# Ten stages on one core: dense values, stores awaited in the next stage, gates between the pieces of the norms, and x turned ahead of the projection of values

## The chip, the cores and the metric

The kernel runs on one core of a Trainium2 chip. What counts is the device time of one execution in microseconds (us), the median of several runs. The core's engines are named as in the profile: PE (TensorE, the matmuls; PEld is its weight load), DVE (VectorE), ACT (ScalarE), POOL (GpSimd) and SP (SyncE), which here only issues DMAs. Each engine runs its own instructions in order and waits on semaphores for the others.

## The reference

An input x of 8 sequences of 1024 rows of 256 features goes through four blocks, each followed by a layer norm of x + block(x):

```
x = ln(x + attention(x))          # 16 heads of 16 features, full softmax over 1024 keys
x = ln(x + local(x))              # twice: 8 heads of 64, windows of 128 keys and the 128 before,
                                  #   q, k normalised and rotated; then x + gated network:
                                  #   h = ln(shift(x)); a, g = split(h @ w1 + b1); x + (a * gelu(g)) @ w2 + b2
x = ln(x + ttt(x))                # a scan over 64 steps of 16 tokens with weights that are updated on the way
x = ln(x + x @ W.T + b + (x @ V_r) @ C.T)
```

All is float32 in and out. Attention's queries and keys are split into three bf16 parts, whose products stand for the float32 one.

## The kernel before

`model` runs ten stages one after the other, each written as a `Job` with its own block of instructions, its own memory on alternate sides of SBUF, and its own semaphores. In order, with the names' prefixes: `attn_project` (pj), `attn_core` (co), `attn_close` (cl), `window_attn` (wa) and `gated_ffn` (gf) for the first layer, the same two for the second, `ttt_project` (tp), `ttt_scan` (ts), `ttt_close` (tc). Rows go from stage to stage through DRAM.

**A loop** is written per engine as a list of steps with lags and given to `pipelined` (L68): at iteration s the step (f, lag) works on item s - lag, in the order of the list. So the list is the order of that engine's instructions.

**A seam.** Each Job has four parts that another stage runs for it. `constants` loads its weights; the stage before runs it on SP at its own item 1. `clear` sets what has to be zero or one; the stage before runs it on POOL at its start. `first` loads the first inputs; the stage before runs it on SP (pj: on ACT) behind its last stores. Then SP waits until every store of its stage has landed (`stored`), the block ends, `close` (L45) clears the semaphores, and a barrier of all engines follows. The next stage starts behind it.

**pj** (L105) works on 16 chunks of 512 rows: PE multiplies (`project`, 16 matmuls for q and k, 16 for the values), ACT adds the bias, POOL and DVE make the three bf16 parts, DVE adds the values' bias. SP's order per chunk is `load(t)`, `store(t - 1)`: one load of x (512 KB) and then ten stores, six of 256 KB for q and k and four of 256 KB for the values. The value rows are laid out with 16 ones behind each head's 16 features, which later give the sum of probabilities.

**co** (L265) has 32 units, each four heads of one sequence. Its PE works on row scores, column scores and the product with values (`times_v`, L469). SP loads a unit's values, 512 KB, in `load_values` (L355). POOL has nothing to do but the next stage's `clear`.

**cl** (`attn_close`, L622) has 16 chunks: heads are divided by their sums and projected, x added, and normalised.

**wa** has 64 tiles of 128 rows. Its PE list begins `(project_v, 2), (turn_x, 0), (scores((0, 1)), 1)`: `project_v` (L1018) projects the values of the tile two before into `vo_ps`, whose previous content ACT copies to `oT`; `turn_x` (L999) turns the new tile's x. POOL's `norm_p` (L1176) normalises probabilities. On SP the next stage's `constants` stand ahead of the load of tile 2, and they wait in their middle for the next stage's `clear` (`set_`).

**gf** has 16 chunks of 512 rows. PE makes, per chunk, five pairs of tiles a and g (L1453, in two buffers each), a tail of half a pair (L1460), the turn of the next chunk (L1441), and the product with w2 (L1471, L1474). DVE does the gates `hg = (a + bias) * gelu(g)` (L1596, tail L1605), the addition (L1618) and the norm of its input: `measure` (L1574 to L1581), POOL's root, `normalise` (L1587). The second layer's gf also has to do the block's closing layer norm: `measure2` (L1625 to L1631), POOL's `root2`, `norm` (L1637). DVE's list is

```
steps = [(measure, 0), (fold, 0), (gate(range(0, 3)), 1), (normalise, 0), (gate(range(3, MAIN)), 1), (gate_tail, 1), (add, 1)]
if base is not None:
    steps = [(norm, 2)] + steps + [(measure2, 1)]
```

## Time and profile before

| | |
|---|---|
| median of 3 runs | 6099.06 us (6098.57 to 6099.65) |
| the profiled execution | 6097.05 us |
| its span | 6095.3 us |
| PE busy in the span | 5603.0 us (92%) |
| DVE, ACT, POOL busy | 3907.7, 3165.8, 1919.3 us |

The stages in the span: pj from 0 to 206, co from 224 to 1826, cl from 1840 to 1967, wa from 1972 to 2920, gf from 2924 to 3433, wa from 3437 to 4388, gf from 4391 to 4955, tp from 4960 to 5293, ts from 5302 to 5727, tc from 5731 to the end.

All durations are of one execution. A time in the timeline is the start from the span's begin, the number behind it the length of that group. What stands in brackets is the idle time of the engine ahead of the instruction, and what ended it. SPq is SP's issuing of DMAs, not their transfer.

### The profile page before, as it was taken

Reading aid. Unit: us, or ns where it says so; the run is one execution under the profiler, and the core shown is the slowest. Engines: PE = TensorE matmul, PEld = TensorE weight load, DVE = VectorE, ACT = ScalarE, POOL = GpSimd, SP = SyncE. Lnnn points to the kernel's source line nnn. Section 1 sums busy time; section 2 is a strip of 40 time slices with the busy share of each in tenths; the row PEclk is TensorE's granted clock in tenths of the full one; section 3 lists DMA queues with packets and bytes.
Section 4 is the critical chain, followed back from the end, with each engine's and each line's share of the span. In section 5 each row is a group of like instructions: output and inputs, shape, how many; then the busy total and the mean of one; then the engine's idle time right before and its main releaser. Section 6 shows DMA issues by size and latency. Waiting matters only on the chain. (4 is left out here: it accounts for less than half of the span.)

```text
span 6095.3 us, 122427 instructions
## 1 busy us (share of the span) xinstructions
PE 5603.0 (92%) x34096; PEld 3165.7 (52%) x34096; DVE 3907.7 (64%) x9514; ACT 3165.8 (52%) x7351; POOL 1919.3 (31%) x2127
## 2 busy tenths in 40 slices
PE   8799999999987999999999899999999989888677
PEld 4222222222224666666555566666655556666566
DVE  6788888888845666666333466666533334488787
ACT  2177777777772666666211266666511112266566
POOL 2000000000003666666111266666512100066454
PEclk9799999999997999999999999999999999999888
DMA  7855555566526100010211100001221137655332
GB/s 227 179 80 80 79 82 84 84 84 86 80 45 203 30 28 30 29 31 27 81 52 52 38 30 29 29 30 31 62 66 58 55 98 235 217 178 163 112 100 80
DMA packets 537167, 512.49 MB, mean 84 GB/s; under 512 B 79552, under 2 KB 441377, under 8 KB 536993
## 3 DMA queue, kind: packets, MB, share of 16 engines
q1 hardware_dynamic: 536032, 509.08, 34.7%
q10 hardware_dynamic: 960, 1.57, 0.1%
q14 instruction: 125, 1.02, 0.1%
q8 instruction: 50, 0.82, 0.1%
HBM read 332.37 MB, written 176.78 MB: 84 GB/s over the span
## 5 line engine op out<-in xcount | busy, mean ns | idle before, releaser
L553 DVE TENSOR_REDUCE co_neg_max<-co_row_ps 128x1 f32<-128x1024 f32 x1024 | 1219.3, 1217 | 266.8 <-PE co_row_ps L449 264.7
L522 ACT ACTIVATE co_probs<-co_col_ps 128x512 f32<-128x512 f32 x2048 | 1115.1, 599 | 443.6 <-PE co_col_ps L466 381.5
L466 PE MATMUL co_col_ps<-co_q,co_k 99*128 99x512 bf16 x2048 | 711.3, 384 | 29.8 <-ACT co_probs L522 25.8
L1176 POOL TENSOR_TENSOR wa_probs<-wa_probs,wa_recip 128x512 f32<-128x512 f32 x512 | 521.3, 1039 | 466.1 <-DVE wa_recip L1217 466.1
L449 PE MATMUL co_row_ps<-co_k,co_q 96*128 96x512 bf16 x2048 | 635.0, 392 | 25.1 <-DVE co_idb L547 18.2
L1205 DVE CUSTOM_DVE_ANT_0 wa_sim<-wa_s_ps,wa_mask 128x256 f32<-128x256 f32 x1024 | 375.6, 414 | 402.8 <-PE wa_s_ps L1040 383.1
L1101 ACT ACTIVATE wa_probs<-wa_sim,wa_low 128x256 f32<-128x256 f32 x1024 | 510.4, 501 | 193.4 <-DVE wa_low L1205 193.4
L475 PE MATMUL co_o_ps<-co_probs,co_v 128*32 128x512 f32 x4096 | 549.9, 609 | 45.7 <-DVE co_o_sb L578 42.3
L466 PEld LDWEIGHTS co_col_ps<-co_q,co_k 99*128 99x128 bf16 x2048 | 195.9, 97 | 690.4 <-ACT co_probs L522 469.5
L908 POOL MEMSET wa_zero<- 8x256 f32 x2 | 0.6, 301 | 1627.3 <-POOLq L48 1627.3
L1488 ACT ACTIVATE gf_ge<-gf_g_ps,gf_bias 128x512 f32<-128x512 f32 x160 | 109.9, 687 | 763.4 <-PE gf_g_ps L1453 763.4
L1009 PE MATMUL wa_qk_ps<-wa_w,wa_hT 128*128 128x512 f32 x1024 | 479.6, 611 | 1.0 <-ACT wa_hT L1090 1.0
L1159 POOL TENSOR_TENSOR wa_inv<-wa_ssq,wa_power 128x8 f32<-128x8 f32 x256 | 418.8, 1636 | 103.4 <-DVE wa_ssq L1244 89.8
L1121 ACT COPY wa_pT<-wa_p_ps 128x512 f32<-128x512 f32 x512 | 274.9, 589 | 322.3 <-PE wa_p_ps L1054 322.3
L1453 PE MATMUL gf_g_ps<-gf_hT,gf_wg 128*128 128x512 f32 x640 | 322.5, 628 | 29.9 <-DVE gf_hg L1596 28.1
L449 PEld LDWEIGHTS co_row_ps<-co_k,co_q 96*128 96x128 bf16 x2048 | 198.3, 99 | 230.7 <-DVE co_neg_max L553 47.6
L1596 DVE SCALAR_TENSOR_TENSOR gf_hg<-gf_a_ps,gf_bias,gf_ge 128x512 f32<-128x512 f32 x160 | 118.9, 750 | 309.6 <-PE gf_a_ps L1453 308.4
L1453 PE MATMUL gf_a_ps<-gf_hT,gf_wg 128*128 128x512 f32 x640 | 307.1, 603 | 0.0
L1009 PEld LDWEIGHTS wa_qk_ps<-wa_w,wa_hT 128*128 128x128 f32 x1024 | 186.3, 192 | 231.5 <-issue 229.7
L1164 POOL TENSOR_TENSOR wa_unit<-wa_turned,wa_inv 128x512 f32<-128x512 f32 x256 | 266.9, 1043 | 111.3 <-POOL wa_inv L1159 109.5
L1471 PE MATMUL gf_y_ps<-gf_v,gf_hg 128*128 128x256 f32 x1280 | 293.4, 384 | 8.2 <-DVE gf_hg L1605 8.2
L1040 PE MATMUL wa_s_ps<-wa_kT,wa_qT 64*128 64x256 f32 x2048 | 292.3, 404 | 0.5 <-ACT wa_qT L1140 0.5
(238 smaller groups left out, 10007.4 us busy)
## 6 DMA issues: line engine op xcount, KB each, us to landing
co_q<-qk_parts SPq DMA_DIRECT2D x378, 128.0 KB, 9.5
co_k<-qk_parts SPq DMA_DIRECT2D x378, 128.0 KB, 12.3
ts_rc<-rec SPq DMA_DIRECT2D x63, 641.0 KB, 4.2
qk_parts<-pj_split SPq DMA_DIRECT2D x96, 256.0 KB, 2.8
rec<-tp_recs SPq DMA_DIRECT2D x16, 1028.0 KB, 5.4
values<-pj_v SPq DMA_DIRECT2D x64, 256.0 KB, 3.5
co_v<-values SPq DMA_DIRECT2D x32, 512.0 KB, 14.9
wa_xr<-x SPq DMA_DIRECT2D x128, 128.0 KB, 2.0
```

What stands on the lines that cost most here:

```text
L449: mm = pe.matmul(row_ps[u % 2][:, half], q1[p][0:ROWS, h, qt * P:(qt + 1) * P], k1[p][0:ROWS, h, half * CH:(half + 1) * CH], start=True, s ...
L466: pe.matmul(col_ps[pos % 3][:], k2[p][0:K2, h, kt * P:(kt + 1) * P], q2[p][0:K2, h, qc * CH:(qc + 1) * CH], start=True, stop=True).then_in ...
L475: mm = pe.matmul(o_ps[32 * h:32 * h + 32, :], v[p][:, kt, 32 * h:32 * h + 32], probs[m % 4][:, h], start=(kt == 0), stop=(kt == KT - 1))
L522: act.activation(probs[m % 4][:, h], col_ps[place(m, h) % 3][:], ACT.Exp, scale=float(EA) ** -0.5).then_inc(col_read, 1)
L553: ve.tensor_reduce(neg_max[p][:, u:u + 1], row_ps[u % 2][:].rearrange("r a n -> r (a n)"), AXX, ALU.max, negate=True).then_inc(maxed, 1)
L1009: mm = pe.matmul(qk_ps[i][:], hT[p][:, c], w[:, c, i * INNER:(i + 1) * INNER], start=(c == 0), stop=(c == DC - 1))
L1101: act.activation(probs[p][:, h], sim[:, h], ACT.Exp, bias=low[:, h:h + 1], scale=-1.0, accum_out=total[:, h:h + 1]).then_inc(exped, 1)
L1159: pool.tensor_tensor(inv[:, i], ssq[:, i], power[:], ALU.pow).then_inc(inv_done[i], 1)
L1176: pool.tensor_tensor(part, part, recip[:, 2 * g:2 * g + 2].rearrange("r (h e) -> r h e", e=1).to_broadcast([P, 2, 2 * WIN]), ALU.mult).the ...
L1205: ve.tensor_tensor_reduce(out=sim[:, h], in0=s_ps[j][:, g % 2], in1=mask[p][:], scale=-1.0, scalar=3e38, op0=ALU.add, op1=ALU.min, accum_o ...
L1453: mm = pe.matmul(bank[:], wg[:, c, lo:lo + P], hT[p][:, c], start=(c == 0), stop=(c == DC - 1))
L1471: pe.matmul(y_ps[j][:, a], hg[:, m, lo:lo + P], v[:, m], start=(m == 0), stop=False)
```

## The change

1. **Stores awaited later.** `stored` (and co's `recip_out`) are now semaphores that outlive their stage. The waits for a stage's last stores stand in `finish`, which the next stage runs: on SP ahead of the constants of the stage after it, and on POOL ahead of that one's `clear`. `first` is issued ahead of the last stores instead of behind them (pj: three chunks ahead of the end, on SP instead of ACT). 
2. **Clears moved.** wa: at tile 1, behind `norm_p(0)`; gf: at chunk 0; cl: at chunk 0; ts: at step 2. They stood at the stage's start.
3. **Dense values.** pj stores values as they are (one store of 512 KB a chunk, q and k in three of 512 KB), co loads 256 KB a unit and POOL copies them between the ones (`widen`). pj has four buffers of x instead of two; SP's order is still `load(t)`, `store(t - 1)`.
4. **cl** is written out in full, and issues wa's constants in seven parts at chunks 2 to 8 instead of in one piece at chunk 1.
5. **wa**: `turn_x` ahead of `project_v` on PE.
6. **gf**: DVE's pieces of the norms stand one each between two gates; `add` and `root2` have a lag of 2 instead of 1.

The diff, cut to its core:

```diff
@@ Stage, Job
+    def late_sem(self, name):
+        self.late.append(self.nc.alloc_semaphore(f"{self.name}_{name}"))
+        return self.late[-1]
-    def close(self):
+    def close(self, spent):
         self.stack.close()
-        self.nc.clear_and_free_semaphores(self.sems)
+        self.nc.clear_and_free_semaphores(self.sems + spent)
         self.nc.all_engine_barrier()
+    def begin(self, eng):
+        for part in range(self.parts):
+            self.constants(eng, part)
@@ attn_project
-    x = [st.sb(f"x{i}", [P, DC, CH]) for i in range(2)]
+    x = [st.sb(f"x{i}", [P, DC, CH]) for i in range(4)]
-    v = [st.sb(f"v{i}", [P, TPC, HA, 2 * EA]) for i in range(2)]
+    v = [st.sb(f"v{i}", [P, TPC, D]) for i in range(2)]
+    def finish(eng):
+        for p in range(2):
+            eng.wait_ge(stored[p], 64 * NC // 2 + 16)
                 for j in range(3):
-                    for which in range(2):
-                        sp.dma_start(parts[j, which, k].rearrange("m r n -> r m n")[:, :, p * CH:(p + 1) * CH],
-                                     split[p][:, j, 2 * which:2 * which + 2]).then_inc(stored[p], 16)
+                    sp.dma_start(parts[j, batch].rearrange("w m r n -> r (w m) n")[:, :, half * CH:(half + 1) * CH],
+                                 split[half][:, j]).then_inc(stored[half], 16)
                 sp.wait_ge(v_done, t * 2 + 4)
                 sp.sem_inc(passed, 1)
-                for g in range(QUADS):
-                    sp.dma_start(values[k, g].rearrange("(j r) n -> r j n", r=P)[:, p * TPC:(p + 1) * TPC],
-                                 v[p][:, :, 4 * g:4 * g + 4].rearrange("r j h e -> r j (h e)")
-                                 ).then_inc(stored[p], 16)
+                sp.dma_start(values[batch].rearrange("(j r) n -> r j n", r=P)[:, half * TPC:(half + 1) * TPC], v[half][:]
+                             ).then_inc(stored[half], 16)
-                    after.constants(sp)
-            pipelined(sp, NC, [(load, 0), (store, 1), (prepare_next, 0)])
-            for p in range(2):
-                sp.wait_ge(stored[p], 160 * NC // 2 + 16)
+                    after.begin(sp)
+                if isinstance(t, int) and t == NC - 3:
+                    after.first(sp)
+            pipelined(sp, NC, [(load, 0), (store, 1), (prepare_next, 0)], peel=4, unroll=4)
@@ attn_project, ACT
-            after.first(act)
@@ attn_core
+                if static and t == NI - 1:
+                    after.first(sp)
                 store(t, k, 0)
-            after.constants(sp)
+            before.finish(sp)
+            after.begin(sp)
             store(NI - 1, 0, 1)
-            after.first(sp)
             store_recip(NI - 1, 0, 1)
-            for qc in range(2):
-                sp.wait_ge(stored[qc], 64 * NI + 64)
-                sp.wait_ge(recip_out[qc], 16 * NI)
+                if m == 0:
+                    pe.wait_ge(v_done, t + 1)
+            before.finish(pool)
             after.clear(pool)
+            def widen(t, k, p):
+                pool.wait_ge(in2[p], k * 208 + 208)
+                pool.sem_inc(passed, 1)
+                pool.tensor_copy(v[p][:, :, :, 0:EA], dense[p][:].rearrange("r a (h e) -> r a h e", h=4)
+                                 ).then_inc(v_done, 1)
+            pipelined(pool, NI, [(widen, 0)])
@@ attn_close
-                        after.constants(sp)
+                        before.finish(sp)
+            def prepare_next(t, k, p):
+                if 2 <= t < 2 + after.parts:
+                    after.constants(sp, t - 2)
+                if t == NC - 1:
+                    sp.wait_ge(zeros_out, 16)
+                    after.first(sp)
+            pipelined(sp, NC, [(load, 0), (prepare_next, 0), (store, 4)], peel=NC)
@@ window_attn
                 elif t == 1:
-                    after.constants(sp)
+                    before.finish(sp)
+                    after.begin(sp)
-            pipelined(pe, NT, [(project_v, 2), (turn_x, 0), (scores((0, 1)), 1), (project(1), 0), (project(0), 0),
+            pipelined(pe, NT, [(turn_x, 0), (project_v, 2), (scores((0, 1)), 1), (project(1), 0), (project(0), 0),
-            after.clear(pool)
+            def clear_next(t, k, p):
+                if isinstance(t, int) and t == 1:
+                    before.finish(pool)
+                    after.clear(pool)
+            pipelined(pool, NT, [(norm_p(1), 2), (lengths(1), 0), (lengths(0), 0), (norm_p(0), 1), (clear_next, 0)])
@@ gated_ffn, DVE
-            steps = [(measure, 0), (fold, 0), (gate(range(0, 3)), 1), (normalise, 0), (gate(range(3, MAIN)), 1), (gate_tail, 1), (add, 1)]
+            steps = [(gate((0,)), 1), (add, 2), (gate((1,)), 1)]
             if base is not None:
-                steps = [(norm, 2)] + steps + [(measure2, 1)]
+                steps += [(measure2, 2)]
+            steps += [(gate((2,)), 1), (measure, 0), (fold, 0), (gate((3,)), 1), (normalise, 0), (gate((4,)), 1),
+                      (gate_tail, 1)]
+            if base is not None:
+                steps += [(norm, 2)]
             pipelined(ve, NC, steps)
```

How instructions move, at three places. First DVE in the second layer's gf, where the program's end is written out (the gates of its last chunk, and what stands around them). Before, the norm of chunk 14 stands ahead of all seven gates of chunk 15, its addition and moments behind:

```order
L1637 TENSOR_SCALAR gf1_out0<-gf1_res0,gf1_mv20,gf1_rstd20 128x256 x4
L1596 SCALAR_TENSOR_TENSOR gf1_hg<-gf1_a_ps0,gf1_bias,gf1_ge0 128x512
L1596 SCALAR_TENSOR_TENSOR gf1_hg<-gf1_a_ps1,gf1_bias,gf1_ge1 128x512
L1596 SCALAR_TENSOR_TENSOR gf1_hg<-gf1_a_ps0,gf1_bias,gf1_ge0 128x512
L1596 SCALAR_TENSOR_TENSOR gf1_hg<-gf1_a_ps1,gf1_bias,gf1_ge1 128x512
L1596 SCALAR_TENSOR_TENSOR gf1_hg<-gf1_a_ps0,gf1_bias,gf1_ge0 128x512
L1605 SCALAR_TENSOR_TENSOR gf1_hg<-gf1_g_ps1,gf1_bias_t,gf1_ge1 64x256
L1605 SCALAR_TENSOR_TENSOR gf1_hg<-gf1_a_ps1,gf1_bias_t,gf1_ge1 64x256
L1618 TENSOR_TENSOR gf1_res1<-gf1_y_ps0,gf1_xb1 128x512
L1618 TENSOR_TENSOR gf1_res1<-gf1_y_ps1,gf1_xb1 128x512
L1625 BN_STATS gf1_stats2<-gf1_res1 128x6 x4
```

Now, the same engine and place:

```order
L1659 SCALAR_TENSOR_TENSOR gf1_hg<-gf1_a_ps0,gf1_bias,gf1_ge0 128x512
L1681 TENSOR_TENSOR gf1_res0<-gf1_y_ps0,gf1_xb0 128x512
L1681 TENSOR_TENSOR gf1_res0<-gf1_y_ps1,gf1_xb0 128x512
L1659 SCALAR_TENSOR_TENSOR gf1_hg<-gf1_a_ps1,gf1_bias,gf1_ge1 128x512
L1688 BN_STATS gf1_stats2<-gf1_res0 128x6 x4
L1692 BN_AGGR gf1_mv20<-gf1_stats2 128x2 x4
L1694 TENSOR_SCALAR gf1_var20<-gf1_mv20 128x4
L1659 SCALAR_TENSOR_TENSOR gf1_hg<-gf1_a_ps0,gf1_bias,gf1_ge0 128x512
L1659 SCALAR_TENSOR_TENSOR gf1_hg<-gf1_a_ps1,gf1_bias,gf1_ge1 128x512
L1659 SCALAR_TENSOR_TENSOR gf1_hg<-gf1_a_ps0,gf1_bias,gf1_ge0 128x512
```

The addition and the moments of chunk 14 moved one iteration later, to between the gates 0, 1 and 2 of chunk 15; in the loop `measure` and `normalise` fill the two free places behind gates 2 and 3.

Second POOL at the start of the first wa (names gf0 are the next stage's memory). Before:

```order
L1342 MEMSET gf0_zero 8x256
L1343 MEMSET gf0_power 128x4
L1159 TENSOR_TENSOR wa0_inv<-wa0_ssq,wa0_power 128x8 [waits co_stored1]
L1164 TENSOR_TENSOR wa0_unit<-wa0_turned,wa0_inv 128x512 [waits co_passed,co_gathered1]
L1159 TENSOR_TENSOR wa0_inv<-wa0_ssq,wa0_power 128x8 [waits co_stored0]
L1164 TENSOR_TENSOR wa0_unit<-wa0_turned,wa0_inv 128x512 [waits co_recip_out1,co_gathered0]
```

Now (semaphores are printed by the name under which their number was first used):

```order
L1206 TENSOR_TENSOR wa0_inv<-wa0_ssq,wa0_power 128x8 [waits wa0_unit_done0,co_o_read]
L1211 TENSOR_TENSOR wa0_unit<-wa0_turned,wa0_inv 128x512 [waits wa0_qkT_mm0,pj_stored1,co_gathered1]
L1223 TENSOR_TENSOR wa0_probs0<-wa0_probs0,wa0_recip 128x512 [waits wa0_recip_done]
L1223 TENSOR_TENSOR wa0_probs0<-wa0_probs0,wa0_recip 128x512
L1394 MEMSET gf0_zero 8x256 [waits cl_stored1,cl_stored0]
L1395 MEMSET gf0_power 128x4
```

The clears moved behind the lengths of tiles 0 and 1 and the probabilities of tile 0. On SP the load of tile 2 (`wa0_xf0`) stands behind a DMA that waits for them (`pj_x_in0` is gf's `set_` here):

```order
L1412 DMA gf0_idf<-ident 128x128
L1414 DMA gf0_v<-w2 128x5x256 [waits pj_x_in0]
L1415 DMA gf0_v<-w2_tail 128x256
L1417 DMA x2<-gf0_zero 8x256
L953 DMA wa0_xf0<-x0 128x128 [waits co_shift_in0]
L954 DMA wa0_xs0<-x0 128x128
```

This order of SP is as before; what it waits for has moved.

Third PE in the same stage, at tile 2. Before:

```order
L1026 MATMUL wa0_qk_ps0<-wa0_idf,wa0_unit 128x128 x4
L1018 MATMUL wa0_vo_ps<-wa0_w,wa0_hT0 128x512 x2
L999 MATMUL wa0_ty_ps<-wa0_idf,wa0_xf0 128x128
L999 MATMUL wa0_ty_ps<-wa0_idf,wa0_xs0 128x128
L1040 MATMUL wa0_s_ps0<-wa0_kT,wa0_qT 128x256
```

Now:

```order
L1074 MATMUL wa0_qk_ps0<-wa0_idf,wa0_unit 128x128 x4
L1047 MATMUL wa0_ty_ps<-wa0_idf,wa0_xf0 128x128
L1047 MATMUL wa0_ty_ps<-wa0_idf,wa0_xs0 128x128
L1066 MATMUL wa0_vo_ps<-wa0_w,wa0_hT0 128x512 x2
L1088 MATMUL wa0_s_ps0<-wa0_kT,wa0_qT 128x256
```

The turn of tile 2 went ahead of the projection of tile 0's values, in every iteration.

## Rows read from the trace of the kernel before

**Rows 1.** Stage windows: stretch, length, busy us (instructions) per engine, clock, DMA share, GB/s.

```profile
225.00:1825.00 1600.00, 1515.13 (x8219) 438.58 (x8221) 1273.97 (x1310) 1116.61 (x2080) 0.00 (x0) 0.97 0.56 80
...
2924.00:3430.00 506.00, 497.27 (x1706) 299.25 (x1707) 149.38 (x360) 88.52 (x145) 55.57 (x36) 0.98 0.18 55
...
4391.00:4952.00 561.00, 521.60 (x1712) 305.25 (x1712) 200.23 (x566) 88.52 (x145) 107.43 (x63) 0.95 0.19 61
```

**Rows 2.** PE's waits, second gf: waiting and awaited line, total us, times, longest.

```profile
PE gf_g_ps L1453 <- DVE gf_hg L1596: 28.1, 14, 2.1
```

**Rows 3.** PE's waits in pj, same columns.

```profile
PE pj_pqk L182 <- DMA pj_x<-xT: 30.9, 13, 9.1
```

**Rows 4.** Timeline from pj to co: start, length, engine, line.

```profile
211.06 7.55 SPq L160 DMA_DIRECT2D values<-pj_v  x4
223.84 0.23 DVE L547 CAST co_idb<-co_idf 128x128 bf16<-128x128 f32 x1 [15.26 <-PEq L48]
```

**Rows 5.** Timeline of DVE in the second gf, one chunk.

```profile
4611.23 1.29 DVE L1618 TENSOR_TENSOR gf_res<-gf_y_ps,gf_xb 128x512 f32<-128x512 f32 x2 [10.55 <-PE gf_y_ps L1474]
...
4615.70 1.38 DVE L1637 TENSOR_SCALAR gf_out<-gf_res,gf_mv,gf_rstd 128x256 f32<-128x256 f32 x4 [1.13 <-POOL gf_rstd L1534]
4617.00 1.40 DVE L1574 BATCH_NORM_STATS2 gf_stats<-gf_x 128x6 f32<-128x256 f32 x4
...
4619.26 1.41 DVE L1596 SCALAR_TENSOR_TENSOR gf_hg<-gf_a_ps,gf_bias,gf_ge 128x512 f32<-128x512 f32 x2
...
4632.46 0.75 DVE L1596 SCALAR_TENSOR_TENSOR gf_hg<-gf_a_ps,gf_bias,gf_ge 128x512 f32<-128x512 f32 x1 [2.68 <-PE gf_a_ps L1453]
```

**Rows 6.** Timeline of PE at the same place.

```profile
4616.28 1.88 PE L1453 MATMUL gf_a_ps<-gf_hT,gf_wg 128*128 128x512 f32 x4
4620.07 3.44 PE L1453 MATMUL gf_g_ps<-gf_hT,gf_wg 128*128 128x512 f32 x4 [1.91 <-DVE gf_hg L1596]
```

**Rows 7.** Timeline of SP's issues in pj, one chunk.

```profile
124.27 3.47 SPq L155 DMA_DIRECT2D qk_parts<-pj_split  x6
128.08 3.05 SPq L160 DMA_DIRECT2D values<-pj_v  x4
```

**Rows 8.** The page's groups of instructions: busy us, mean ns, idle before.

```profile
L1164 POOL TENSOR_TENSOR wa_unit<-wa_turned,wa_inv 128x512 f32<-128x512 f32 x256 | 266.9, 1043 | 111.3 <-POOL wa_inv L1159 109.5
```

**Rows 9.** The page's DMA issues: count, KB each, us to landing.

```profile
co_v<-values SPq DMA_DIRECT2D x32, 512.0 KB, 14.9
wa_xr<-x SPq DMA_DIRECT2D x128, 128.0 KB, 2.0
```

**Rows 10.** A window inside cl while wa's tables load, columns as before.

```profile
1848.00:1852.00 4.00, 4.00 (x9) 2.38 (x8) 0.96 (x2) 0.00 (x0) 0.00 (x0) 0.50 0.99 161
```

**Rows 11.** Timeline from co to cl.

```profile
1826.61 2.41 SPq L397 DMA_DIRECT2D co_total<-co_o_sb  x4
...
1834.80 0.40 SPq L405 DMA_DIRECT2D recips<-co_recip  x1
1840.24 0.34 SPq L918 DMA_DIRECT2D wa_idf<-ident  x1
```

**Rows 12.** Timeline of SP in cl, the third chunk's loads.

```profile
1854.49 1.27 SPq L669 DMA_DIRECT2D cl_recip<-recips  x4
```

**Rows 13.** Timeline of PE in cl.

```profile
1861.45 3.77 PE L733 MATMUL cl_share_ps<-cl_recip,cl_spread 16*128 16x512 f32 x4 [7.11 <-DMA cl_h<-heads]
```

**Rows 14.** Waits of PE's weight loads in the first wa.

```profile
PEld wa_vo_ps L1018 <- ACT wa_oT L1134: 12.5, 32, 0.9
```

**Rows 15.** Timeline of POOL at the start of the first wa.

```profile
1998.64 2.04 POOL L1176 TENSOR_TENSOR wa_probs<-wa_probs,wa_recip 128x512 f32<-128x512 f32 x2
```

**Rows 16.** Timeline of PE at the same place.

```profile
1999.64 3.27 PE L1018 MATMUL wa_vo_ps<-wa_w,wa_hT 128*128 128x512 f32 x4
```

**Rows 17.** Timeline from tp to ts.

```profile
5293.18 0.58 SPq L1781 DMA_DIRECT2D xq<-tp_tq  x1
...
5302.09 0.42 DVE L2309 TENSOR_TENSOR ts_gain<-ts_gain 128x256 f32<-128x256 f32 x1 [8.99 <-PEq L48]
```

More of the change, by code:

```diff
@@ L613, in _ @@
             invert(NI - 1, 1)
[L615 removed]
+    return Job(st, run, clear, constants, first, finish)
 EPS = 1e-5
@@ L688, in first, with finish, run @@
             load_h(eng, t, 0, t)
-    def run(after):
+    def finish(eng):
+        for p in range(2):
+            eng.wait_ge(stored[p], 16 * NC // 2 + 16)
+    def run(before, after):
         share_ps = [[st.ps(f"share_ps{i}{c}", [P, CH]) for c in range(DC)] for i in range(2)]
@@ L938, in first, with finish, run @@
             load_x(eng, t, 0, t)
-    def run(after):
+    def finish(eng):
+        for p in range(2):
+            eng.wait_ge(stored[p], 16 * NT // 2 + 16)
+    def run(before, after):
         ty_ps = st.ps("ty_ps", [P, 2, D])
@@ L1368, in first, with finish, run @@
         load_halves(eng, 0, 0)
-    def run(after):
+    def finish(eng):
+        for p in range(2):
+            eng.wait_ge(stored[p], 16 * NC // 2 + 16)
+    def run(before, after):
         if base is not None:
@@ L1738, in first, with finish, run @@
         load_x(eng, 0, 0)
-    def run(after):
+    def finish(eng):
+        for p in range(2):
+            eng.wait_ge(stored[p], 16 * STORES * (NC // 2 + 1))
+    def run(before, after):
         recs = [st.sb(f"recs{i}", [P, TPC, REC]) for i in range(2)]
@@ L2084, in first, with finish, run @@
             load_rec(eng, u, u)
-    def run(after):
+    def finish(eng):
+        for p in range(RING):
+            eng.wait_ge(stored[p], 16 * NS // RING + 16)
+    def run(before, after):
         w_ps = [st.ps(f"w_ps{q}", [P, HC, SQ, P]) for q in range(4)]
```

254 lines of the change are left out of this document (136 added, 118 removed).

## The prediction

> **What bounds the kernel now.** I read the table of stage windows first. The kernel is ten stages one after the other, so a change in one stage counts once, and each stage has its own limit. TensorE (PE) is busy 1515 of 1600 us in attention's core, 497 of 506 us in the first gated network and only 522 of 561 us in the second, whose matmuls are the same [rows 1]. The 24 us more of busy time there are matmuls at a lower granted clock (0.95 against 0.98), and the rest is waiting. Second I read PE's list of waits in each stage: where PE is the bound, only what stands there can be won. It names 28.1 us in the second gated network, all of one kind, PE waiting for a gate of DVE [rows 2], and 30.9 us in the first stage, waiting for x [rows 3]. Third came the timelines around each seam between two stages, where every engine is idle: PE and DVE stand still for 15 us at the first [rows 4].
>
> **The second gated network.** Per chunk DVE adds, takes moments, normalises the chunk before and measures the next in one run (4611.23 to 4619.2), and only then takes the first two gates together, 1.41 us for both [rows 5]. PE has two buffers for gates and so stops 1.91 us; the four matmuls behind it take 3.44 us, where four of the same form ahead of it took 1.88 [rows 6]. The change puts one gate between every two of these pieces. Between two gates DVE has 2.68 us in which it waits for PE anyway [rows 5]. The largest filler, the measuring of the next chunk, runs from 4617.00 to 4619.26, 2.26 us; the addition is 1.29 us; both fit. The final normalising (1.38) goes behind the tail's gate, where PE turns and multiplies by w2 for six us. Nothing but the gates has to be in time, so each chunk should take what it takes in the first gated network. What goes is the row of waits, 28.1 us [rows 2], and the slow matmuls behind them, 521.6 - 497.3 = 24.3 us [rows 1], together 52.4. About 2 us of these are at the two ends, where the networks differ anyhow. Gain **50.5 us**; bounds 44 (a filler overruns in some chunks) and 52.
>
> **The first stage, projection.** After its first load PE waits 12 times for x, together 30.9 - 9.1 = 21.8 us [rows 3]. SP issues a chunk's load behind ten stores, 3.47 us for six of qk and 3.05 us for four of values [rows 7]; there will be three of twice the size and one with all the values in half their bytes, so the load is issued some 4 us earlier and meets 2.5 MB a chunk, not 3. That covers a mean wait of 1.8 us. The four x buffers by themselves do not: the load still stands behind the store of two chunks ago. Against it: the next stage's twelve loads are now issued by SP at step 13, ahead of the load of chunk 14. At 0.58 us each, the price of the six stores, they take 7 us of SP. Part of it runs while PE has a chunk's work in hand, and I take 4.5 us lost, between 0 and 7. Net **-17** (-22 to -10).
>
> **Projection to core.** DVE's last work ends 15.26 us before the first of the next stage at 223.84; in between SP issues four value stores in 7.55 us and waits till they have landed [rows 4]. With one dense store and no landing to await, what is left is one issue and the barrier, about 2 us: **-13** (-14 to -11).
>
> **Attention's core.** It gains a copy of 128x512 on POOL for each of the 32 units, to widen the dense values. POOL does nothing in this stage [rows 1]; its operation of that size takes 1.04 us [rows 8]. PE needs it at the first of a unit's product with values. A unit lasts 1600 / 32 = 50 us. Its values' load is issued once the products of the unit before the last are done, by the order some 43 us ahead of PE's first use, and lands after 14.9 us [rows 9], so about 28 us of slack stand against 1 us: **0** (-3 to +3). The load halves in bytes but its rows are now 256 B. Where rows of that size moved, in the next stage, DMA was 0.99 busy at 161 GB/s [rows 10], so I count on no relief for the queues here. The Trainium skill, DMA: Bandwidth & Descriptors (Specifications), wants at least 512 B a descriptor for line rate; by that rule too the halved load would cost about what the full one did, 0 either way, and the trace agrees with its 161 GB/s.
>
> **Core to close.** Now: the last product is stored from 1826.61, then the next stage's loads are issued, then the last reciprocals at 1834.80, their landing is awaited, and the next stage starts at 1840.24 [rows 11]. The loads move ahead, the landing goes: reciprocals can leave at about 1831.5, the start follows at 1833. **-7.4** (-8 to -6).
>
> **Close.** The next stage's constants, issued in one piece from 1840.24, hold the third chunk's loads till 1854.49; PE waits 7.11 us for it [rows 11 to 13], and the work behind runs at the lower of the clock's two levels (granted 0.50 in [rows 10]), some 3.7 us more. In seven parts, from step 2 on, they are behind those loads. They still have to move while PE wants its chunks, some MB in the queues of the chunk loads; I charge 4 us of the 10.8: **-7** (-12 to -3).
>
> **Local attention, steady** (two stages). The weight loads of the value projection wait 12.5 us in 32 waits, 0.39 us each, for the copied oT [rows 14]. The turn of x, 0.43 us on PE, now stands there. A weight load runs ahead of its matmul, so not all of its wait shows; I take three quarters: **-9** each, **-18** (-25 for all, -12 for half).
>
> **Local attention, start** (two stages). This part loses. SP issues the feed-forward's constants at tile 1 and stops in them for POOL's clears. Those stood at the start of the stage; now they come behind POOL's normalising of tile 0, which ends at 2000.68 [rows 15]. The x of tile 2 is queued behind that wait. Clears of about 0.4 (an estimate), five issues of 0.5 to 0.58 [rows 7] and 2.0 of landing [rows 9] give 2005.6 to 2006. PE wants it, by the new order, at 1999.64, ahead of the value projection, which began then and took 3.27 us [rows 16]; now it waits till the turn is done. **+6** each, **+12** (+6 to +18).
>
> **The other seams.** From the second projection to the scan: last store 5293.18, eight loads, start 5302.09 [rows 17]; about 1.4 us of it stay for the store's end and the barrier: **-6.9**. The six other seams lose 22 loads from their path, by 0.58 us [rows 7] 13 us, by 0.9 of the scan's 20 us. Two of the loads' eight at the second projection are waited for soon after, so I take **-14** (-11 to -20). The first gated network itself never stalls: 0.
>
> **Sum.** -50.5 -17 -13 +0 -7.4 -7 -18 +12 -6.9 -14 = -121.8 us. The profiled execution took 6097.05 us (span 6095.3), which gives 5975.2; the median of the runs is 2.0 above the profiled one, so I say **5976**. All terms at their better bounds give about 5940, all at their worse 6014; they are separate mechanisms, so 5957 to 5997 holds this case.
>
> **Rivals.**
> (a) The gates still come late in the second gated network: normalising needs POOL's root, and for its fellow, that of the final norm, DVE waits 1.13 us [rows 5], and only one gate lies between. If that root is late every chunk, the next gate slips and PE stalls as before; 50 us are not won: 6026. Against it: 1.13 us is well below the 2.68 between two gates. Chance 0.07.
> (b) Loads are where the gain is lost: the twelve early loads and the split constants reach x and the chunk loads at the worst time (first stage -8 instead of -17), and both starts of local attention cost 15 us, because the delay of tile 2 passes on to tile 3's load: 5976 + 9 + 18 = 6003. For it: SP is one queue in order, and each part puts something ahead of a load that PE wants. Chance 0.16.
> (c) Slower than before. The widening copy makes every product with values late. It decides if landing plus copy exceed the slack of 28 us; then each unit pays the excess, 32 times, and above 3.8 us a unit the 122 us are gone. At 5 us too late: 5976 + 160 = 6136. Against: landing is 14.9 us. Chance 0.03.
> (d) The deferral does nothing at the seams, since the next stage's first instruction still waits for loads that land as late as before: 41 us back, 6017. Against: in [rows 4] and [rows 11] the engines start when SP has had its stores landed, long behind the loads. Chance 0.02.
>
> **How the numbers follow.** The forecast has 0.72. From 5957 to 6008 the range holds nine tenths of it and of (b), 0.79 in all. A measurement of this kernel tells 0.2%, 12 us, from no change. Only (c) ends slower, 0.03; about 0.01 lies within 0.2%; 0.96 is faster.
>
> **What would show it.** In the second gated network PE's list of waits loses its gate row, the window drops from 561 to about 511 us. In the first stage PE's waits for x after the first fall from 21.8 to some 5 us, and one of these stands near chunk 14. In each local attention a new wait of 5 to 7 us of PE for x of tile 2 appears, and the row of oT is gone. At the seams no engine is idle over 4 us but for the core's end. In the core the copy shows on POOL, 32 times about 1 us, without a wait of PE on it. The forecast is wrong if the second gated network's window stays above 530 us, or if the core's window moves by more than 5 us.

## The result: 1.3% faster, a third less than forecast

The changed kernel takes 6015.2 us in the median of 4 runs (6011.07 to 6021.3); the kernel before, beside it, 6098.82 us (6096.46 to 6099.65). The ratio is 0.9867, with a 95% interval of 0.9854 to 0.9879. The forecast was 5976 us, with a range to 6008, so 84 us of the forecast 122 came, and the time lies outside the range.

The profiled execution took 6021.3 us (span 6019.5 us), the longest of the four, and 75.8 us less in its span than the one before. For the comparison I took from both traces PE's first start and last end in each stage. A stretch is a stage from its first matmul to its last, a seam what lies between two stretches; the last two columns are what changed, by the forecast and by the traces. Stretches of stages whose code is the same in two kernels agree to 1 to 4 us (the core between 1580.5 and 1582.9 us in eight traces); the second gf and the last stage vary more, and are taken up below.

| | before, us | after, us | forecast | measured |
|---|---|---|---|---|
| pj stretch | 196.99 | 194.01 | -17 | -3.0 |
| seam pj to co | 18.18 | 6.32 | -13 | -11.9 |
| co stretch | 1601.54 | 1582.89 | 0 | **-18.7** |
| seam co to cl | 16.23 | 7.60 | -7.4 | -8.6 |
| cl stretch | 116.03 | 105.91 | -7 | -10.1 |
| wa, both stretches | 1897.75 | 1892.34 | -6 | -5.4 |
| first gf stretch | 505.85 | 506.57 | 0 | +0.7 |
| second gf stretch | 557.03 | 545.74 | -50.5 | **-11.3** |
| seam tp to ts | 13.24 | 10.10 | -6.9 | -3.1 |
| the six other seams | 50.45 | 39.70 | -14 | -10.8 |
| tp and ts stretches | 750.66 | 750.26 | 0 | -0.4 |
| tc stretch | 347.57 | 354.39 | 0 | +6.8 |

Two terms failed by a lot, downwards, in pj and in the second gf, and one gain stands in a place where the change was to bring nothing. The windows that answer to [rows 1] (same columns) show the same at a glance:

```profile
210.00:1792.00 1582.00, 1505.23 (x8220) 438.07 (x8222) 1273.76 (x1310) 1119.20 (x2080) 20.19 (x34) 0.98 0.58 77
2867.00:3374.00 507.00, 499.28 (x1712) 299.70 (x1712) 174.90 (x361) 88.56 (x145) 55.63 (x36) 0.98 0.18 55
4328.00:4874.00 546.00, 514.15 (x1712) 306.82 (x1712) 256.51 (x555) 88.57 (x145) 106.87 (x63) 0.96 0.21 63
```

In the third row DVE is busy 256.5 us, against 200.2 in [rows 1], for the same work. That is the clue to the second gf. The gates' row of [rows 2] is gone from PE's waits in that stage, and another stands there:

```profile
PE gf_turn L1500 <- DVE gf_xn L1650: 21.5, 16, 2.3
PE gf_y_ps L1530 <- DVE gf_hg L1668: 9.0, 16, 1.1
```

The timelines of one chunk, DVE, POOL and PE in turn, answer to [rows 5] and [rows 6]:

```profile
4621.06 0.75 DVE L1659 SCALAR_TENSOR_TENSOR gf_hg<-gf_a_ps,gf_bias,gf_ge 128x512 f32<-128x512 f32 x1 [0.54 <-PE gf_a_ps L1512]
4621.83 5.41 DVE L1650 TENSOR_SCALAR gf_xn<-gf_x,gf_mv,gf_rstd 128x256 f32<-128x256 f32 x4
4627.17 0.74 DVE L1659 SCALAR_TENSOR_TENSOR gf_hg<-gf_a_ps,gf_bias,gf_ge 128x512 f32<-128x512 f32 x1
```

```profile
4620.69 1.01 POOL L1576 TENSOR_TENSOR gf_rstd<-gf_var,gf_power 128x4 f32<-128x4 f32 x1 [2.60 <-DVE gf_var L1644]
4621.67 2.36 POOL L1586 TENSOR_TENSOR gf_xsum<-gf_xr,gf_b 128x1024 f32<-128x1024 f32 x1
4624.10 2.35 POOL L1588 TENSOR_TENSOR gf_xb<-gf_xsum,gf_xbase 128x1024 f32<-128x1024 f32 x1
```

```profile
4627.38 1.09 PE L1500 MATMUL gf_turn<-gf_idf,gf_xn 128*128 128x128 f32 x8 [1.28 <-DVE gf_xn L1650]
4628.99 6.27 PE L1530 MATMUL gf_y_ps<-gf_v,gf_hg 128*128 128x256 f32 x20 [0.53 <-DVE gf_hg L1668]
```

The three fillers between the gates fit as the forecast had it. But the four instructions that normalise the next input take 5.41 us, and before they took 1.37 at their old place. In these 5.4 us POOL makes its two additions of the residual, 2.36 and 2.35 us, and DVE's block ends 0.8 us after the second. The first two of the four take 2.34 and 2.50 us, each ending 0.15 us after one of the additions; the other two take 0.40 us each. They fall together because POOL goes from the root straight to its additions, and at the same time (4621.81, 0.11 us after the root) DVE ends the gate behind which the normalising stands; in the 14 chunks behind the first two it starts 0.13 to 0.15 us after the root's end. In the old order POOL's additions stood behind the root as well, but DVE came to the normalising at least 4 us after the root, behind a gate that had waited for PE, when POOL had all but finished (1.37 us in 12 of the chunks behind the first, 1.6 to 1.8 in the three in which the last addition still ran).

PE then stops 1.28 us for the turn and 0.53 for the tail, and in the last 7 of the 14 steady periods the matmuls behind are slow too: twenty take 6.27 us, 4.58 in the seven before. These are a chunk's twenty in a fast and in a slow period, in the columns of [rows 1]:

```profile
4562.60:4567.18 4.58, 4.58 (x22) 3.78 (x22) 1.36 (x4) 0.23 (x1) 0.00 (x0) 1.00 0.43 122
4628.99:4635.26 6.27, 6.27 (x22) 4.93 (x22) 1.36 (x4) 0.23 (x1) 0.00 (x0) 0.73 0.61 176
```

The granted clock is 1.00 (the level of 2.4 GHz) in the one and 0.73 in the other, because it stood at 0.50 (1.2 GHz) for 3.4 us of it, right behind PE's two stops. The trace has seven such falls in these seven periods and none in the seven before. The period from turn to turn is 32.36 us in the first seven and 34.03 in the last, against 30.53 in the first network. So of the 39 us by which this stretch is longer than the first network's, 26 are PE's stops in all 14 periods and 12 the lower clock in seven.

### The profile page after: what moved, and what is told of

It reads as the page before. It is cut to its first block and busy times, and to the rows that moved or that the text cites. A ratio compares the mean times of both kernels' runs of the same rounds, so it can differ in the third digit from the quotient of the medians.

```text
span 6019.5 us, 121901 instructions
## 1 busy us (share of the span) xinstructions
PE 5577.8 (93%) x34096; PEld 3159.2 (52%) x34096; DVE 3994.1 (66%) x9514; ACT 3170.0 (53%) x7351; POOL 1938.5 (32%) x2159
## 5 line engine op out<-in xcount | busy, mean ns | idle before, releaser
L565 POOL COPY co_v<-co_dense 128x512 f32<-128x512 f32 x32 | 19.8, 620 | 1488.0 <-DMA co_dense<-values 1488.0
L1512 PE MATMUL gf_g_ps<-gf_hT,gf_wg 128*128 128x512 f32 x640 | 307.6, 603 | 1.8 <-ACT gf_hT L1560 1.8
```

The source lines that it names most:

```text
L1512: mm = pe.matmul(bank[:], wg[:, c, lo:lo + P], hT[p][:, c], start=(c == 0), stop=(c == DC - 1))
```

## The experiments

All kernels are compared with the kernel before that ran beside them (medians 6096.5 to 6099.7 us). Verdicts on a stage rest on the stretches of their traces, since single runs of the changed kernel differ by 10 us. Each experiment has one profiled execution, and its stretches are those of that one.

**1. POOL's additions behind the normalising.** The changed kernel, with

```diff
                 pool.wait_ge(added, t * 2 + 2)
+                if base is not None:
+                    pool.wait_ge(xn_done, t * TPC + 3 * TPC)
```

> The changed kernel, and in the second gated network POOL's two additions for the residual (2.36 and 2.35 us) wait until DVE has normalised the chunk. Theory A (DVE's normalising, 1.37 us in the kernel before and 5.41 us in the changed one, is held up by POOL's additions that run at the same time): normalising takes about 1.4 us again, PE's waits for it (21.5 us) go, the period per chunk falls from 32.35 and 34.03 to about 30.5 us, the stage's PE stretch from 545.7 to about 507, the kernel from 6015 to about 5977 us. Theory B (normalising is slow for its place between two gates, or for the root that comes late): it stays at 5.4 us or starts later, and the time stays at 6015 within 5 us. The Trainium skill, SBUF - State Buffer (on which engines interfere), has DVE in its two-port form and GpSimd exclude each other, which would be theory A.

5973.7 us (5970.65 to 5980.64), ratio 0.9796 (0.978 to 0.9813). The timelines of DVE and POOL in the second gf:

```profile
4596.97 1.38 DVE L1652 TENSOR_SCALAR gf_xn<-gf_x,gf_mv,gf_rstd 128x256 f32<-128x256 f32 x4
4599.64 0.75 DVE L1661 SCALAR_TENSOR_TENSOR gf_hg<-gf_a_ps,gf_bias,gf_ge 128x512 f32<-128x512 f32 x1 [1.28 <-PE gf_a_ps L1512]
```

```profile
4598.51 2.37 POOL L1588 TENSOR_TENSOR gf_xsum<-gf_xr,gf_b 128x1024 f32<-128x1024 f32 x1 [1.67 <-DVE gf_xn L1652]
```

The normalising takes 1.38 us at the same place between the same gates, the stretch 504.9 us instead of 545.7. Theory A holds: one added wait is worth 41 us. The Trainium skill, SBUF — State Buffer (Who interferes with whom), says that a `tensor_scalar` of DVE, in a mode that uses both its port pairs, and an instruction of GpSimd shut each other out: whichever issues first holds the shared pair for its whole length. In the changed kernel POOL's addition started at 4621.67 and DVE's block at 4621.83, and the trace agrees with its 5.41 us; the mode itself is in no trace.

The first network has one addition of 2.35 us behind its root. There the normalising takes 2.9 to 3.3 us behind the first chunk of the changed kernel and 1.37 in the one before, and its period stays 30.53 us, so these 2 us found room between two gates.

**2. The old order in the gated networks.** The changed kernel with DVE's step list, and the lags of `add` and `root2`, as before:

```diff
-            steps = [(gate((0,)), 1), (add, 2), (gate((1,)), 1)]
...
+            steps = [(measure, 0), (fold, 0), (gate(range(0, 3)), 1), (normalise, 0), (gate(range(3, MAIN)), 1), (gate_tail, 1), (add, 1)]
+            if base is not None:
+                steps = [(norm, 2)] + steps + [(measure2, 1)]
```

> The changed kernel with DVE's old order in both gated networks (measure, fold, gates 0 to 2, normalise, gates 3 and 4, tail, add) and the old lags of add and root2; all else as changed. If the traces compare part by part, the second gated network's PE stretch goes back from 545.7 to about 557 us, the first stays at 506, and the kernel takes about 6015 + 11 = 6026 us. If the new order's gain is larger than the traces say (the deferred waits cost something in this stage), the stretch is above 557.

6022.46 us (6019.23 to 6025.21). The stretch is 553.75 us, 8 more than with the new order where 11 were expected, and PE's list has its old row again:

```profile
PE gf_g_ps L1512 <- DVE gf_hg L1659: 28.2, 14, 2.1
```

So the new order as it stands is worth some 8 us, and 49 with the wait of experiment 1 (553.75 against 504.90), which is the size that the forecast gave it. The old order with that wait was not run, so how the 49 us divide between the two is open; in the old order the additions touched the normalising in three chunks only.

**3. The twelve early loads, two chunks later.**

```diff
-                if isinstance(t, int) and t == NC - 3:
+                if isinstance(t, int) and t == NC - 1:
                     after.first(sp)
```

> The changed kernel, but the first stage issues the next stage's twelve loads two chunks later, behind its last own load of x. Theory A (the 12.6 us that PE waits for x of chunk 14, and the slow matmuls behind, 9.91 us in place of 7.13, come from these loads standing ahead of it on SP and in the DMA queues): the wait falls to under 1 us, the stage's PE stretch from 194.0 to about 179 us, the seam to the next stage grows by 0 to 5 us, the kernel about 6015 - 13 = 6002 us. Theory B (chunk 14 waits for something else, such as its buffer or the stores): the stretch stays within 3 us of 194.

First what they do in the changed kernel. SP's issues and PE's timeline around chunk 14:

```profile
160.65 4.58 SPq L366 DMA_DIRECT2D co_q<-qk_parts  x6
165.27 2.77 SPq L366 DMA_DIRECT2D co_k<-qk_parts  x6
168.15 0.38 SPq L162 DMA_DIRECT2D pj_x<-xT  x1
168.66 2.23 SPq L171 DMA_DIRECT2D qk_parts<-pj_split  x3
171.00 4.42 SPq L175 DMA_DIRECT2D values<-pj_v  x1
```

```profile
179.32 9.91 PE L196 MATMUL pj_pqk<-pj_x,pj_w 128*128 128x512 f32 x16 [12.60 <-DMA pj_x<-xT]
```

The load of x left SP 7.5 us late, as the forecast had it, and then took 11 us to be there, behind 1.5 MB of the early loads; the median of the stage's loads of x is 6.1 us. The matmuls behind the wait take 9.91 us where those of the other chunks take 7.13: the granted clock was 0.50 from 171.3 to 184.9. With the edit the kernel takes 5996.69 us (5989.83 to 6002.2), ratio 0.9834. PE's waits in the first stage and the seam:

```profile
PE pj_pqk L196 <- DMA pj_x<-xT: 15.8, 12, 9.3
PE co_row_ps L466 <- DMA co_k<-qk_parts: 10.6, 1, 10.6
```

The stretch is 178.51 us, 15.5 less, and the seam 10.6 instead of 6.3 us; the clock does not fall in this stage. Theory A, in size too: 11.2 us for both. The median fell by 18.5, in part for another reason: in this profiled execution the second gf's stretch was 534.3 us instead of 545.7. All waits behind the first come to 6.5 us where [rows 3] had 21.8, so the fewer stores did their part.

**4. Thirty-two idle instructions on ACT.**

```diff
             act.sem_inc(biased, 4)
+            for _ in range(32):
+                act.sem_inc(passed, 1)
             act.wait_ge(w_in, 48)
```

> The changed kernel with 32 idle semaphore increments more on ACT at the start of the first stage; nothing else. In attention's core of the kernel before ACT stands still 3.05 us with nothing awaited, 12 times, once per iteration of its loop; in the changed kernel it never does, and PE's stretch there is 1582.9 instead of 1601.5 us, though that loop's code is the same. Theory A (it is where ACT's code lies: the twelve DMAs that ACT no longer issues moved the loop, so that its jump back finds its code still loaded): with the padding the loop lies at least as far on as before, the gaps of 3 us come back, PE's stretch is about 1601 us, the kernel about 6015 + 18 = 6033 us. Theory B (dense values, smaller loads, or POOL's copy made the core faster): no gaps, 1583 us, 6015. The Trainium skill, Runtime: NRT and Kernel Launch (instruction fetch mechanics), tells that a jump to code outside the loaded window has to fetch it first, as theory A.

6030.29 us (6026.42 to 6039.72). The views are ACT's waits in the core and the page's row of the queue that loads instructions (q14: packets, MB, share). First the kernel before, then this one:

```profile
ACT co_probs L522 <- PE co_col_ps L466: 381.5, 508, 18.6
ACT co_shift_t L516 <- PE co_col_ps L457: 61.0, 1, 61.0
ACT co_probs L522 <- issue: 36.5, 12, 3.2
```

```profile
q14 instruction: 125, 1.02, 0.1%
```

```profile
ACT co_probs L543 <- issue: 22.8, 9, 2.9
```

```profile
q14 instruction: 127, 1.04, 0.1%
```

In the changed kernel ACT's list has no row of "issue", and its queue moved half as much:

```profile
q14 instruction: 61, 0.50, 0.0%
```

Theory A: the padding alone brings back both the packets and the gaps. The size was missed; the stretch is 1613.9 us, not 1601.

The times of the packets say more. In the kernel before this queue moves five packets in each iteration of ACT's loop (two units, 96 to 98 us) from 424 to 1654 us, and in each of the twelve gaps one of them is under way; the first gap is from 425.8 to 428.8 us, with a packet at 426.5. In the changed kernel it moves none between 396.9 and 1664.9 us. With the padding each of the nine gaps again has a packet under way, at two places of the iteration instead of one.

**5. The clears of local attention back at its start.**

```diff
                 pool.sem_inc(stored[p], 16)
+            before.finish(pool)
+            after.clear(pool)
...
-            pipelined(pool, NT, [(norm_p(1), 2), (lengths(1), 0), (lengths(0), 0), (norm_p(0), 1), (clear_next, 0)])
+            pipelined(pool, NT, [(norm_p(1), 2), (lengths(1), 0), (lengths(0), 0), (norm_p(0), 1)])
```

> The changed kernel, but in both local attentions POOL waits for the stage before's stores and clears the next stage's memory at its start, not behind tile 0's probabilities. Theory A (PE's wait of 6.5 us for x of tile 2, and the slow matmuls behind it, come from the constants that wait for this clear on SP ahead of that load): the wait goes, the second period falls from 23.3 and 23.7 us to about 15 to 17, each PE stretch from about 946 to 938 us, the kernel from 6015 to about 5999 us. Theory B (tile 2's x would be late anyway, by the constants' own transfers): each stretch stays within 2 us of 946.

The changed kernel's timelines of SP and PE at the start of the first wa show the loss as forecast: SP stops from 1922.6 to 1947.2 inside the constants, and x of tile 2 is issued behind it.

```profile
1922.11 0.48 SPq L1412 DMA_DIRECT2D gf_idf<-ident  x1
1947.23 0.38 SPq L1414 DMA_DIRECT2D gf_v<-w  x1
1947.65 0.53 SPq L1415 DMA_DIRECT2D gf_v<-w_tail  x1
1948.22 0.33 SPq L1417 DMA_DIRECT2D x<-gf_zero  x1
1948.67 0.33 SPq L953 DMA_DIRECT2D wa_xf<-x  x1
```

```profile
1952.62 0.48 PE L1047 MATMUL wa_ty_ps<-wa_idf,wa_xf 128*128 128x128 f32 x1 [6.52 <-DMA wa_xs<-x]
```

With the edit 5997.95 us (5995.76 to 6002.41), ratio 0.9835, stretches 938.4 and 939.6 us instead of 945.9 and 946.4, and that wait is gone. Theory A, 14.4 us for both.

**6. The old order of turn and projection.**

```diff
-            pipelined(pe, NT, [(turn_x, 0), (project_v, 2), (scores((0, 1)), 1), (project(1), 0), (project(0), 0),
+            pipelined(pe, NT, [(project_v, 2), (turn_x, 0), (scores((0, 1)), 1), (project(1), 0), (project(0), 0),
```

> The changed kernel with PE's old order in local attention (the values of tile t - 2 projected ahead of the turn of tile t). Theory A (the turn covers the wait for the copied oT, which took the period per pair of tiles from 28.99 to 28.66 us): the periods go back to 14.35 and 14.64 us, 10 us more in each of the two stages; at the start the late x of tile 2 holds the turn but no longer the projection ahead of it, up to 3 us less each: kernel about 6015 + 14 to 20 = 6029 to 6035 us. Theory B (the shorter period comes from elsewhere, since the same stages also lost their waits for stores): periods stay at 14.24 and 14.42, 6015 us or a few less.

6023.45 us (6021.25 to 6024.94); stretches 953.4 and 953.6 us, 7.3 more each. The row of [rows 14] falls to 5.4 us with the new order and is 12.4 again with the old (waits of PE's weight loads in the first wa, changed kernel and then this one):

```profile
PEld wa_vo_ps L1066 <- ACT wa_oT L1182: 5.4, 29, 0.9
```

```profile
PEld wa_vo_ps L1066 <- ACT wa_oT L1182: 12.4, 32, 0.9
```

Theory A: the periods are 14.35 and 14.65 us again, not 14.24 and 14.42, which is 9.5 us from tile 3 to the last; the start is the same within 0.4 us, and behind the last tile the old order is 2 us faster. The kernel as a whole lost 8 us and not 14 or more, because in this profiled execution the second gf's stretch was 537.2 us instead of 545.7; see the end of the next section.

**7. The kernel before, with the twelve loads on SP.**

```diff
             pipelined(act, NC, [(bias, 0)])
-            after.first(act)
...
             pipelined(sp, NC, [(load, 0), (store, 1), (prepare_next, 0)])
+            after.first(sp)
             for p in range(2):
```

> The kernel before, in which the first stage's end issues the next stage's twelve loads on SP behind its last stores instead of on ACT; nothing else. Theory A (ACT stands still in attention's core because its loop lies twelve instructions further on than in the changed kernel): the twelve gaps of 3 us vanish, PE's stretch in the core falls from 1601.5 to about 1582 us; the seam ahead of it grows by the 7 us that the twelve issues take, the kernel about 6099 - 19 + 7 = 6087 us. Theory B (the change's dense values or smaller loads are needed for it): the stretch stays at 1601 and the kernel becomes slower, about 6106 us.

6084.58 us (6081.31 to 6085.75, 10 runs), ratio 0.9975 (0.9965 to 0.9984). The core's stretch falls from 1601.5 to 1579.4 us, ACT's row of "issue" is gone, and the queue has

```profile
q14 instruction: 58, 0.48, 0.0%
```

The seam grew by 6.4 us (24.56). Nothing of the dense values is in this kernel, so the 18.7 us that the core gained in the changed one are not theirs. They come from ACT's twelve DMA instructions that stood ahead of its loop; here their leaving is worth 22.1 us. Some 10 us of the changed kernel's gain are matmuls of the same number at a higher clock: PE is busy 1515.1 us in [rows 1] and 1505.2 in the changed kernel, and behind the stage's start, where it is low in all traces, the granted clock falls to 0.50 six times in the core before, four times in experiment 4, once in experiment 9 and never in the changed kernel and here.

**8. Three mends together** (the edits of 1, 3 and 5).

> The changed kernel with three mends together: POOL's additions in the second gated network behind the normalising, the first stage's early loads behind its last own load, and the clears of local attention at its start. If the three are separate, the gains add: 41 us (measured alone 6015 to 5974), 19 us (5997 alone) and the 16 us expected of the clears, 5939 us in all. If they share a cause or collide, less: above 5950 us.

5949.48 us (5941.64 to 5953.07), ratio 0.9754 (0.9738 to 0.977). 66 us of the expected 76 came in the medians, between the two cases. Nothing collides: the stages are as in the single experiments, second gf 506.57, wa 938.55 and 939.52, pj 179.06 us. It is the expectation that added too much, since it took medians: experiment 3's 19 us held a good part of the second gf's variation. By stretches and the seam the three single gains are 41, 11 and 14 us, 66 in all.

**9. Twelve idle instructions on ACT** instead of 32.

> The changed kernel with 12 idle semaphore increments more on ACT, as many as the DMAs that ACT issued in the kernel before. With 32 of them the queue that loads ACT's code moved 127 packets instead of 61, but PE's stretch in the core was 1613.9 us, 12 more than in the kernel before (125 packets). If the loss depends on where exactly the loop lies, 12 give the kernel before's picture: some twelve gaps of 3 us of ACT at one place of the loop, a stretch of 1601 us, the kernel 6015 + 19 = 6034 us at most, 6030 likely. If it comes at any place in which the loop does not fit, 1614 us as with 32. If 12 are too few to push it over, 1583 and 6015 us.

6018.96 us (6016.58 to 6020.93), core's stretch 1588.6 us.

```profile
q14 instruction: 127, 1.04, 0.1%
```

```profile
ACT co_probs L543 <- issue: 11.3, 4, 2.9
```

None of the three expectations: the queue moves as many packets as with 32, but ACT stands still only 4 times, against 9 with 32 and 12 in the kernel before, each time with a packet under way. That the queue moves packets anew in every iteration is shown; why ACT waits in some iterations and not in others stays open.

**10. The early loads in SP's idle time**, in the kernel of experiment 8.

```diff
-            pipelined(sp, NC, [(load, 0), (store, 1), (prepare_next, 0)], peel=4, unroll=4)
+            pipelined(sp, NC, [(load, 0), (prepare_next, 0), (store, 1)], peel=4, unroll=4)
```

> The kernel with the three mends together, and in the first stage the twelve early loads stand between the last own load of x and the store of chunk 14, while SP would wait for DVE (SP issued nothing from 173.1 to 179.2 us). There PE waited 10.3 us for the k parts at the seam. If that wait is the issue's lateness alone, the loads land some 9 us earlier and the seam is 6.3 us as in the changed kernel: 5949 - 4 = 5945 us. If the loads disturb the x of chunk 15, which is in flight then, PE waits for it some 3 to 8 us and nothing is gained or up to 5 us are lost.

5949.81 us (5945.72 to 5950.58): no difference. The seam is 6.0 us, 4.3 less, and the stretch 182.9, 3.8 more. What the seam gains, the x of the last chunk in flight loses, so the second case came. Experiments 8 and 10 beat both kernels by the same.

## Why the prediction was wrong, step by step

**Second gated network: wrong in one step.** That DVE's long run made PE's waits, that each filler fits between two gates, and that some 50 us hang on it was right (experiments 1 and 2: 49 us). The step that failed is "nothing but the gates has to be in time", with the durations of DVE's pieces taken from where they stood. The normalising costs 1.37 us only while POOL rests. Nor is it true that only the gates have to be in time: PE's turn waits for the normalising itself, 21.5 us in 16 waits, and the tail's gates behind it are late by it, 9.0 us. The clock, which the forecast had seen at 0.95 in [rows 1], then fell again behind these stops in half of the chunks. Rival (a) had the right neighbourhood and the wrong mechanism: the root is not late, it comes 0.1 us before DVE is free for the normalising, and POOL's additions start right behind it. It gave 50 us lost; 39 were. The warning was there in part in [rows 5], since DVE waited for POOL's root; what was needed was POOL's own timeline beside DVE's, at the time at which each piece would run after the change. The first gated network has only one such addition, and its stretch moved by 0.7 us.

**First stage: one term mis-sized.** Fewer stores brought near what was forecast (waits behind the first 21.8 us before, 6.5 in experiment 3; the stretch there 18.5 us shorter). The early loads were priced at 4.5 us, "between 0 and 7", by SP's issuing alone, since "part of it runs while PE has a chunk's work in hand". They cost 15.5 us of the stretch, less 4.3 which they save at the seam: 12.6 us of waiting and 2.8 us in which the matmuls behind are slow (9.91 for 7.13), at the clock's lower level. None of the issuing was hidden: PE waits for x in most chunks, so a load that leaves 7.5 us late is 7.5 us late for PE. The other 5 us of the wait are the transfer behind the 1.5 MB, which was left out of the sum.

**Attention's core: wrong, on the good side.** The copy on POOL takes 0.62 us where 1.04 was taken, and nobody waits for it, as forecast. Nor did the halved load bring relief: it lands after 14.8 us, the full one after 14.9 [rows 9]. The copy's group on the profile's page is

```profile
L565 POOL COPY co_v<-co_dense 128x512 f32<-128x512 f32 x32 | 19.8, 620 | 1488.0 <-DMA co_dense<-values 1488.0
```

The 18.7 us are ACT's. In the kernel before, the row "issue: 36.5, 12" stood in ACT's waits, and I read only PE's, whose row for it names `co_probs` as what PE waited for. That a part removed from ACT's program ahead of this stage would change a loop in it was in no part of the forecast.

**Local attention: right in mechanism, sizes near.** The turn gives 9.5 us a stage from tile 3 to the last, forecast 9, and 7.3 of them are left at the end of the stretch (experiment 6); the late x of tile 2 costs 7.2 a stage (experiment 5), forecast 6; the wait itself, 6.5 us, is at the place and in the size that were named.

**Seams and close.** The first two seams were within 1.2 us. Close gained 10.1 us, forecast 7, of the 10.8 that were to be had: the four us charged for the constants' transfer were too much. Close is also written out in full now, and the two were not tried apart. From tp to ts only 3.1 of 6.9 us came. The loads had gone from there, but the last stores are late, as this timeline of SP shows:

```profile
5200.22 1.31 SPq L2142 DMA_DIRECT2D ts_kqc<-kq  x1
...
5207.52 7.53 SPq L1838 DMA_DIRECT2D kq<-tp_kqT  x4
5215.30 2.21 SPq L1844 DMA_DIRECT2D rec<-tp_crs  x1
...
5219.26 1.26 SPq L1853 DMA_DIRECT2D xq<-tp_tq  x1
```

The eight loads, from 5200.22 on, stand ahead of the last chunk's stores. The four kq stores behind them take SP 7.53 us, against 3.31 at that place before, and the last store leaves 3.2 us after DVE has made what it carries (5216.1); before, it was 0.1 us. That this is the loads' doing was not tried apart.

**The forecast's signs and rivals.** Both of its signs of being wrong came: the second gf's window is at 546 us, above 530, and the core's moved by 18.7 us. The loads of rival (b) did bite, but not in its sizes: the first stage gave 3 us, not 8, and the starts of local attention cost 7.2 us, not 15. That the measured time lies within 2 us of rival (d)'s 6017 is chance: (d) takes 41 us back at the seams, and they gave 34. And 18.7 us that no term held made up for a part of what was lost elsewhere; without them the kernel would stand near 6034. The sum itself gives 5977 (6097.05 - 121.8 + 2.0), not 5976.

**What stays open.** The last stage takes 354.4 us instead of 347.6; in all kernels of the changed family it is between 349.5 and 354.4, in the two of the kernel before 347.6 and 348.6. PE has the same 1164 matmuls there and is busy 262.5 us instead of 258.4; the granted clock is 0.50 for 128 us of the stage instead of 116, which fits these 4 us. In the other traces, too, the stage is longer where the low clock is: 123 to 124 us of it go with 349.5 to 350.6, and 126 to 130 with 352.8 to 354.4. What makes that time longer was not tried. And single runs of one kernel differ by up to 10 us. In the changed one a part of that is the second gf's stretch, which is not the same in traces of the same code there (545.7, 547.7, 540.8, 537.2 and 534.3 us): the granted clock falls for 3.4 us in 7, 8, 4, 2 and none of their chunks behind the first, and each fall makes a chunk 1.7 us longer. With POOL's additions out of the way there is no such fall, and the stretch is 504.9 to 506.6 us in three traces. Why the clock falls in one chunk and not in its like was not found.

## What to carry to other kernels

A duration read from a trace belongs to what its neighbour engine did at that time; before moving a DVE instruction that reads and writes SBUF, lay POOL's timeline beside its new place. A load that is issued early for the next stage costs its transfer ahead of whatever load comes behind it, not only its issue, so it goes behind the last load that anyone waits for. A short stop of PE that comes back in every chunk can cost more than its length: look at the granted clock behind it. And where an engine's waits hold a row of "issue" that returns once per iteration of a loop, look at the instruction queue's packets before looking for a partner that is late.

## What the runs showed of the hardware

ACT's loop in the core is the same code in all kernels, 296 instructions an iteration in the traces of the kernel before and of the changed one. With twelve or more further instructions ahead of it the instruction queue moved 125 to 127 packets in the whole program, without them 58 to 62, and ACT stood still 4 to 12 times, up to 3.2 us. The Trainium skill, Runtime: NRT & Kernel Launch (Instruction fetch mechanics), says that an engine holds two pages of its program and that a jump out of them has to wait for a fetch; the packets agree. The price against the changed kernel's stretch was 6, 19 and 31 us (12 idle instructions, the kernel before, 32 idle instructions), for nearly the same number of packets.

DVE's four instructions of 128x256 from SBUF to SBUF took 1.38 us beside an idle POOL, 3.3 us beside one addition of POOL and 5.41 us beside two. The additions took 2.36 and 2.35 us, as long as without DVE. DVE paid all of it.

TensorE's granted clock fell from 1.00 to 0.50 for 3.4 us behind stops of 1.3 and 0.5 us in some chunks of the second gf, and not behind stops of the same length in others. Each fall cost 1.7 us.
